# Attention's maxima pass: the mask added on VectorE in four add-and-max instructions per bank instead of by a matmul

## The chip, the cores and the metric

The kernel runs on one core of one Trainium2 chip. The metric is the device time of one execution in microseconds; the median of three runs before the change is 475.4 us (475.13 to 475.6). Matrix work runs on TensorE (PE in the profile, PEld for its weight loads), elementwise and reduction work on VectorE (DVE), activations and copies on ScalarE (ACT), a share of preparation on GpSimd (POOL), and most DMAs are issued by SyncE (SP). The engines run their queues in order and meet by semaphores.

## The reference, cut to what matters

Two transformer layers over 8 sequences of 128 rows and 512 columns. Layer 0 is an autocorrelation attention and a low-rank feed-forward, layer 1 a masked grouped attention and a mixture of experts. The change lies in the attention of layer 1:

```
query = q @ w_q.T ; key = k @ w_k.T ; value = v @ w_v.T      # 32 heads in 8 groups of 4, head size 16
scores = einsum('bghnd,bgsd->bghns', query, key) / D_HEAD ** 0.5
scores = where(mask, scores, finfo.min)                       # one mask of 128 x 128 for all sequences
attention = softmax(scores, axis=-1)
out = einsum('bghns,bgsd->bghnd', attention, value)
```

The softmax needs, for each query row and head, the maximum of the scores over the keys that the mask leaves.

## The kernel before, in words

The attention takes two passes over the scores of each sequence b. The first pass (`scores_for_max` on TensorE, `row_maxima` on VectorE) only finds the maxima. The second pass (`scores_less_max`) computes the scores again in the turned layout, with the maxima subtracted inside the matmul and the mask added by a matmul, and ScalarE takes the exponential (L792); `attend` multiplies with the values.

The first pass has 8 banks per sequence, 64 in all, which the text numbers (b,n). One bank of PSUM holds 128 query rows by 512 columns: two heads by two groups by 128 keys. Before the change TensorE fills it by three matmuls: a bf16 matmul of the identity with `never` (the mask as 0 or -2^127), repeated four times over 512 columns, and then two matmuls `bank<-kst,qst` of 256 columns each that add the scores. VectorE takes four maxima by one `reduce_max` over the bank (L1023) into four columns of `mx`. The mask matmul of the second pass (`never[:, 1]`) is another one and stays.

Order of the work. All queues are written out by hand. For sequence 0 the eight banks are made inside the last feed-forward of layer 0 (iteration b = B-2), in two banks of PSUM in turn (0 and 3), with key, query and value projections (`ahead_mm`, `LAST_TURN`) between them; VectorE does the matching `row_maxima` and `ahead_low` items. Then the first three banks of sequence 1 follow. From there on a loop of 64 steps s (8 per sequence) runs on TensorE: `turned_maxima` (only where the eight maxima of a sequence are done, L1435), `scores_less_max(s)`, `attend(s - 2)`, in some steps projections of a later sequence, transposes and output projections, in sequences 4 to 7 a part of the experts (`experts_between`), and last `scores_for_max` of the bank that lies MAX_AHEAD = 3 steps ahead of the next sequence. Nearly all of these banks use one and the same PSUM bank, RING, so the next one waits for `row_max`, that is for VectorE to have read the one before. `turned_maxima` waits for the eighth. VectorE takes the maxima at the head of each step and then does the step's other items (`ahead_low`, `attended`, `choose_experts`, `add_experts`, `turned_gated_low`), in order; ScalarE's copies feed those. The `mx` columns go through a transpose, ScalarE, VectorE (L1028) and a DMA into the rows that the second pass reads.

In the profile all plain matmuls have line L1224, all transposes of a full tile L1234, all VectorE "low part" subtractions L842.

Of the kernel before, what the change touches and what calls it, by code (L numbers as in the profile page):

```python
# [11 lines left out]
ALU = mybir.AluOpType  # L12
# [4 lines left out]
P = 128  # L17
# [65 lines left out]
def flamingo_kernel(nc, x, ctx_in, mask, mask_t, gates, w_base, lora_a, lora_b, lora_w, bias, wq, wk, wv, wo,  # L83
                    moe_a, moe_b, w_router, mats, parity, out):
    with ExitStack() as st:
# [206 lines left out]
        def max_bank(b, n):  # L292

            if b == 0:
                return bank[:, MAX_FIRST[n % 2], :]
            return bank[:, AV_BANK[1] if (b, n) == (1, 1) else RING, :]
# [526 lines left out]
        def _(dve):  # L823
# [194 lines left out]
            def row_maxima(b, n):  # L1018
                half, r = n % 2, n // 2
                dve.wait_ge(score_mm, MAX_BANKS * b + n + 1)  # L1020
                if n == 0 and b >= 2:
                    dve.wait_ge(mT_mm, b - 1)
                v.reduce_max(mx[:, b % 2, :, r, 2 * half:2 * half + 2].rearrange("p e j -> p j e"),  # L1023
                             max_bank(b, n).rearrange("p (j e s) -> p j e s", j=2, e=2), AX).then_inc(row_max, 1)

            def maxima_low(b):
                dve.wait_ge(mT_high, b + 1)
# [192 lines left out]
        def _(pe):  # L1220
# [186 lines left out]
            def scores_for_max(b, n):  # L1407

                half, r, k = n % 2, n // 2, b % HELD
                o = max_bank(b, n)  # L1410
                if n % 2 == 0:
                    pe.wait_ge(stacked[r % 2][k], 192 * (b // HELD) + (192 if r >= 2 or b < HELD else 96))
                if b == 0:
                    if n == 0:
                        pe.wait_ge(v_set, 3)
                    elif n == 1:
                        pe.wait_ge(exp_c, C * B)
                    else:
                        pe.wait_ge(row_max, n - 1)
                elif n == 0:  # L1420
                    pe.wait_ge(mT_low, b)
                elif (b, n) == (1, 1):
                    pe.wait_ge(v_set, 4)
                else:
                    pe.wait_ge(row_max, MAX_BANKS * b + n)
                mm(o, ident_bf[:], never[:, 0, :].unsqueeze(1).broadcast_to([P, 4, S]), stop=False)
                for jl in (0, 1):
                    j = 2 * half + jl
                    last = mm(o[:, jl * 256:(jl + 1) * 256], qst[0:TOP_ROW, k, r, j * P:(j + 1) * P],
                              kst[0:TOP_ROW, k, r, :, :], False, jl == 1)  # L1430
                last.then_inc(score_mm, 1)

            def turned_maxima(b):
# [247 lines left out]
```

## Time and profile before

| | |
|---|---|
| median of 3 runs | 475.4 us (475.13 to 475.6) |
| the profiled execution | 475.4 us, of which the span of instructions is 473.3 us |
| TensorE matmul busy | 424.9 us, 90% |
| VectorE busy | 268.4 us, 57% |
| ScalarE, GpSimd busy | 138.6 us, 127.8 us |
| mean granted TensorE clock | 0.982 of full speed |
| mask matmuls `bank<-never,ident_bf` of both passes | 128, of which 64 in the first pass |
| reductions L1023 | 64, 43.6 us busy |

The profile is one execution of the program. Busy time of TensorE is modelled and its matmuls overlap, so a duration of one is longer than its share of the engine; the distance between starts is the better measure. A timeline row gives the start in us from the span's start, the duration in us, the engine, the line, the operation and how many of them the row merges; a bracket gives the idle time of that engine ahead of it and what ended it.

### The profile page before, as it was taken

How to read it: one execution, taken by the hardware profiler on the slowest of the kernel's cores; microseconds unless marked ns; L12 is line 12 of the kernel's file. 1: busy time of each engine (PE TensorE's matmuls, PEld its weight loads, DVE VectorE, ACT ScalarE, POOL GpSimd, SP SyncE). 2: the span in 40 equal slices, each digit the busy share in tenths (PEclk: the TensorE clock that was granted, in tenths of full speed). 3: DMA queues.
4: the chain of work that ended last, by engine and by line, in shares of the span. 5: the costliest groups of instructions: out<-in, count | busy, mean ns of one | idle time of the engine just before them, and what ended most of it. 6: DMA issues, size and time to landing. Idle time of an engine off the chain costs nothing.

```text
span 473.3 us, 6831 instructions
## 1 busy us (share of the span) xinstructions
PE 424.9 (90%) x2352; PEld 331.1 (70%) x2352; DVE 268.4 (57%) x801; ACT 138.6 (29%) x278; POOL 127.8 (27%) x168
## 2 busy tenths in 40 slices
PE   5687988976889897899989999998999999899996
PEld 2444544434589786798878897786877888678884
DVE  3779999997774845524544346344454243454542
ACT  3443354421334313322332222131231231111110
POOL 2564653744562306788400000000000000000000
PEclk9989999997999998999999999999999999999999
DMA  6795212100113436554622041100200000000001
GB/s 204 231 374 169 63 46 82 30 0 1 32 69 102 151 118 212 176 155 132 197 68 78 27 150 42 54 27 28 74 0 26 0 24 0 24 1 1 22 24 44
DMA packets 21986, 38.54 MB, mean 81 GB/s; under 512 B 5801, under 2 KB 9641, under 8 KB 21057
## 3 DMA queue, kind: packets, MB, share of 16 engines
q1 hardware_dynamic: 19888, 31.10, 20.5%
q0 software_dynamic: 1776, 6.95, 4.3%
q8 instruction: 19, 0.31, 0.3%
q14 instruction: 15, 0.11, 0.1%
q10 hardware_dynamic: 288, 0.07, 0.1%
HBM read 25.29 MB, written 8.39 MB: 71 GB/s over the span
## 4 chain that ended last, share of the span: by engine, by line
PE 61%; DVE 24%; issue 6%; SPq 3%; DMA 3%; ACT 2%; POOL 1%; DVEq 0%; ACTq 0%; POOLq 0%
PE bank L1224 56%; PE bank L1234 3%; SPq L417 2%; DVE mx L1023 2%; DVE less L887 2%; DVE delay_terms L916 2%; DVE less L874 2%; DVE wts L899 2%; DVE expc L890 1%; DVE vsum L893 1%; DVE top L881 1%; DVE top L871 1%; DVE X L921 1%; DVE delay_terms L908 1%; DVE bn L854 1%
## 5 line engine op out<-in xcount | busy, mean ns | idle before, releaser
L1023 DVE TENSOR_REDUCE mx<-bank 128x4 f32<-128x512 f32 x64 | 43.6, 688 | 52.7 <-PE bank L1224 52.5
L1224 PEld LDWEIGHTS bank<-vx,ET 128*128 128x128 f32 x512 | 67.3, 192 | 4.4
L1224 PE MATMUL bank<-vx,ET 128*128 128x119 f32 x512 | 67.0, 272 | 0.0
L792 ACT ACTIVATE ET<-bank 128x512 f32<-128x512 f32 x64 | 38.2, 596 | 85.0 <-PE bank L1224 85.0
L499 POOL TENSOR_TENSOR var_eps<-mv,eps 128x1 f32<-128x1 f32 x8 | 1.5, 189 | 198.7 <-DVE mv L838 198.7
L1224 PE MATMUL bank<-never,ident_bf 128*128 128x512 bf16 x128 | 50.3, 393 | 4.7 <-DVE mx L1023 3.8
L1224 PE MATMUL bank<-MA,qp 128*128 128x512 f32 x192 | 50.7, 411 | 1.7 <-DVE X L1112 1.7
L1224 PE MATMUL bank<-MB,WQ 128*128 128x512 f32 x192 | 48.7, 402 | 1.7 <-DVE WQ L842 1.5
L1224 PEld LDWEIGHTS bank<-MA,qp 128*128 128x128 f32 x192 | 35.7, 194 | 9.3 <-DVE X L1112 2.5
L1224 PEld LDWEIGHTS bank<-MB,WQ 128*128 128x128 f32 x192 | 35.0, 188 | 10.2 <-DVE WQ L842 3.0
L1224 PE MATMUL bank<-qst,kst 100*128 100x512 f32 x64 | 37.8, 591 | 0.0
L1224 PE MATMUL bank<-kst,qst 96*128 96x256 f32 x128 | 37.7, 381 | 0.0
L842 DVE TENSOR_TENSOR qp<-bank,qp 128x256 fp32r<-128x256 f32 (+1 forms) x24 | 11.6, 510 | 38.9 <-ACT qp L615 38.9
L1224 PE MATMUL bank<-delay_terms,M 128*128 128x512 f32 x64 | 28.9, 594 | 0.7 <-DVE delay_terms L908 0.7
L1224 PEld LDWEIGHTS bank<-kst,qst 96*128 96x128 f32 x128 | 25.3, 197 | 2.0
L615 ACT ACTIVATE qp<-bank 128x256 fp32r<-128x256 f32 (+1 forms) x24 | 10.0, 453 | 56.3 <-PE bank L1224 28.4
L499 POOL TENSOR_TENSOR var_eps<-stats,eps 128x1 f32<-128x1 f32 x24 | 5.2, 218 | 76.4 <-DVE stats L838 62.6
L1224 PE MATMUL bank<-xq,WQ 128*128 128x256 f32 x192 | 24.4, 284 | 1.3 <-DVE xq L842 1.3
L1224 PE MATMUL bank<-WO,aT 128*128 128x512 f32 x96 | 25.4, 401 | 0.0
L1224 PE MATMUL bank<-W0p,xT 128*128 128x512 f32 x96 | 25.2, 411 | 0.0
L1224 PEld LDWEIGHTS bank<-never,ident_bf 128*128 128x128 bf16 x128 | 12.7, 99 | 16.9 <-issue 12.9
L1224 PEld LDWEIGHTS bank<-xq,WQ 128*128 128x128 f32 x192 | 23.3, 188 | 1.4 <-DVE xq L842 1.4
(148 smaller groups left out, 736.5 us busy)
## 6 DMA issues: line engine op xcount, KB each, us to landing
qst<-q_turn SPq DMA_DIRECT2D x96, 64.0 KB, 2.0
ctx_s<-in_ctx SPq DMA_DIRECT2D x16, 256.0 KB, 2.9
q_turn<-qp SPq DMA_DIRECT2D x4, 1024.0 KB, 4.1
kst<-k_turn SPq DMA_DIRECT2D x96, 32.0 KB, 1.8
X<-in_x SPq DMA_DIRECT2D x8, 256.0 KB, 3.9
spectra<-spectra SPq DMA_DIRECT2D x16, 128.0 KB, 2.4
k_turn<-kp SPq DMA_DIRECT2D x4, 512.0 KB, 3.5
raw<-in_moe_a POOLq DMA_DIRECT2D x8, 256.0 KB, 3.6
```

What stands on the lines that cost most here:

```text
L417: sp.dma_start(kst[32 * slot:32 * slot + 32, b % HELD, r, :, :].rearrange("p e n -> p (e n)").bitcast(F32), k_turn[b // 2 % 2].rearrange(" ...
L499: g.tensor_tensor(var_eps[:, bass.ds(b, 1)], row_stats(p, b, u)[:, 1:2], eps[:], ALU.add).then_inc(eps_added[p], 1)
L615: return a.activation(dst, src, ACT.Copy)
L792: a.activation(ET[:, s % 4, :, :], bank[:, LESS_RING[s % 2], :], ACT.Exp, scale=DH ** -0.5).then_inc(probs, 1)
L842: return v.tensor_tensor(dst, whole, high.bitcast(F32), ALU.subtract)
L874: v.match_replace(less[:, 0, c, 0:S], top16[:, u, c, 0:8], corr[:, c, :], TAKEN).then_inc(less8, 1)
L887: v.match_replace(less[:, 1, c, :], top16[:, u, c, 8:16], less[:, 0, c, :], TAKEN).then_inc(picked, 1)
L899: v.tensor_tensor(wts[:], expc[:], vsum[:, u, 1, :].unsqueeze(2).broadcast_to([P, C, S]), ALU.mult).then_inc(w_built, 1)
L916: v.tensor_tensor(delay_terms[:, 2 + n, :], bank[:, ODD_BANK, :], Cs[b % SETS], ALU.mult).then_inc(odd_prod, 1)
L1023: v.reduce_max(mx[:, b % 2, :, r, 2 * half:2 * half + 2].rearrange("p e j -> p j e"), max_bank(b, n).rearrange("p (j e s) -> p j e s", j=2 ...
L1224: return t.matmul(o, l, r, start=start, stop=stop)
L1234: last = t.transpose(o[:, c * P:(c + 1) * P], src[:, c * P:(c + 1) * P], ident)
```

## The change

VectorE's one reduction per bank becomes four `tensor_tensor_reduce`, one for each head and group. Each reads 128 columns of the bank, adds the bf16 mask from SBUF, writes the sums back into the same columns of the bank, and writes the maximum of them, started from STAND_IN, into one column of `mx`. Only the last of the four signals `row_max`. On TensorE the mask matmul of this pass goes, and the two score matmuls start their halves of the bank themselves. Waits, banks and order stay as they are.

```diff
@@ row_maxima (VectorE)
                 dve.wait_ge(score_mm, MAX_BANKS * b + n + 1)
                 if n == 0 and b >= 2:
                     dve.wait_ge(mT_mm, b - 1)
-                v.reduce_max(mx[:, b % 2, :, r, 2 * half:2 * half + 2].rearrange("p e j -> p j e"),
-                             max_bank(b, n).rearrange("p (j e s) -> p j e s", j=2, e=2), AX).then_inc(row_max, 1)
+                for jl in (0, 1):
+                    for e in (0, 1):
+                        at, j = (2 * jl + e) * S, 2 * half + jl
+                        last = v.tensor_tensor_reduce(max_bank(b, n)[:, at:at + S], max_bank(b, n)[:, at:at + S], never[:, 0, :],
+                                                      1.0, STAND_IN, ALU.add, ALU.max, mx[:, b % 2, e, r, j:j + 1])
+                last.then_inc(row_max, 1)
@@ scores_for_max (TensorE)
-                mm(o, ident_bf[:], never[:, 0, :].unsqueeze(1).broadcast_to([P, 4, S]), stop=False)
                 for jl in (0, 1):
                     j = 2 * half + jl
                     last = mm(o[:, jl * 256:(jl + 1) * 256], qst[0:TOP_ROW, k, r, j * P:(j + 1) * P],
-                              kst[0:TOP_ROW, k, r, :, :], False, jl == 1)
+                              kst[0:TOP_ROW, k, r, :, :])
                 last.then_inc(score_mm, 1)
```

## Rows read from the trace of the kernel before

**Rows 1.** The page: busy time, and the chain that ended last.

```profile
PE 424.9 (90%) x2352; PEld 331.1 (70%) x2352; DVE 268.4 (57%) x801; ACT 138.6 (29%) x278; POOL 127.8 (27%) x168
PE 61%; DVE 24%; issue 6%; SPq 3%; DMA 3%; ACT 2%; POOL 1%; DVEq 0%; ACTq 0%; POOLq 0%
```

**Rows 2.** Busy time by stretch: window, length, engines, granted clock, DMA share, GB/s.

```profile
176.00:184.00 8.00, 5.55 (x26) 4.12 (x25) 4.12 (x9) 1.75 (x3) 2.85 (x6) 0.79 0.52 186
184.00:249.00 65.00, 60.19 (x433) 53.87 (x432) 30.46 (x59) 21.74 (x42) 38.86 (x48) 1.00 0.49 152
```

**Rows 3.** Line L1023's own row, then waits: us in total, times, longest.

```profile
L1023 DVE TENSOR_REDUCE mx<-bank x64: 658/692/694, 162.5 to 360.3; 128x4 f32<-128x512 f32 x64
...
PE bank L1435 <- DVE mx L1023: 7.1, 7, 1.6
...
PE bank L1224 <- DVE mx L1023: 3.8, 6, 2.1
```

**Rows 4.** Timeline, a bank whose maxima are done long before the next.

```profile
206.86 0.38 PE L1224 MATMUL bank<-never,ident_bf 128*128 128x512 bf16 x1 [0.41 <-DVE mx L1023]
...
206.88 0.59 PE L1224 MATMUL bank<-kst,qst 96*128 96x256 f32 x2
...
207.31 0.39 PE L1224 MATMUL bank<-never,ident_bf 128*128 128x512 bf16 x1
...
207.50 0.69 DVE L1023 TENSOR_REDUCE mx<-bank 128x4 f32<-128x512 f32 x1 [0.80 <-PE bank L1224]
...
208.59 3.10 PE L1224 MATMUL bank<-xq,WQ 128*128 128x256 f32 x24
...
211.53 0.39 PE L1224 MATMUL bank<-never,ident_bf 128*128 128x512 bf16 x1
```

**Rows 5.** Timeline of VectorE in layer 0: its operations of 128 columns from PSUM.

```profile
62.13 0.67 DVE L871 MAX8 top<-bank 128x8 f32<-128x128 f32 x3
...
63.11 0.08 DVE L874 MATCH_VALUE_LOAD less<-top,bank 128x8 f32 x1
63.18 0.28 DVE L874 MATCH_REPLACE8 less<-top,bank 128x128 f32<-128x128 f32 x1
63.38 0.08 DVE L874 MATCH_VALUE_LOAD less<-top,bank 128x8 f32 x1
```

**Rows 6.** Timeline, maxima behind another VectorE item, just ahead of rows 4.

```profile
205.35 0.76 DVE L842 TENSOR_TENSOR qp<-bank,qp 128x256 fp32r<-128x256 f32 x2 [4.20 <-ACT qp L615]
...
206.03 0.68 DVE L1023 TENSOR_REDUCE mx<-bank 128x4 f32<-128x512 f32 x1
```

**Rows 7.** Timeline, the eighth bank of a sequence and the transpose of its maxima.

```profile
217.68 0.69 DVE L1023 TENSOR_REDUCE mx<-bank 128x4 f32<-128x512 f32 x1 [0.17 <-PE bank L1224]
...
218.43 0.28 PE L1435 MATMUL bank<-ident,mx 128*32 128x128 f32 x1 [0.79 <-DVE mx L1023]
```

**Rows 8.** Timeline, a bank in a short step, and the next bank's start.

```profile
228.32 0.69 DVE L1023 TENSOR_REDUCE mx<-bank 128x4 f32<-128x512 f32 x1 [0.52 <-PE bank L1224]
...
229.48 0.38 PE L1224 MATMUL bank<-never,ident_bf 128*128 128x512 bf16 x1
```

**Rows 9.** Timeline, TensorE waiting for VectorE items that follow maxima among the experts.

```profile
309.94 1.23 PEld L1224 LDWEIGHTS bank<-MB,WQ 128*128 128x128 f32 x6 [0.21 <-DVE WQ L842]
...
321.07 1.66 PE L1224 MATMUL bank<-MA,qp 128*128 128x512 f32 x6 [0.84 <-DVE X L1112]
```

**Rows 10.** Timeline of the crowded banks: sequence 0, and the start of sequence 1.

```profile
162.49 1.26 DVE L1023 TENSOR_REDUCE mx<-bank 128x4 f32<-128x512 f32 x2
...
163.81 0.39 PE L1224 MATMUL bank<-never,ident_bf 128*128 128x512 bf16 x1
...
166.03 0.39 PE L1224 MATMUL bank<-never,ident_bf 128*128 128x512 bf16 x1
...
177.83 1.26 DVE L1023 TENSOR_REDUCE mx<-bank 128x4 f32<-128x512 f32 x2
...
179.23 0.38 PE L1224 MATMUL bank<-never,ident_bf 128*128 128x512 bf16 x1 [2.13 <-DVE mx L1023]
```

## The prediction

> **What bounds the kernel now.** I read the page first. TensorE is busy for 90% of the span and VectorE for 57%, and the chain that ended last is 61% TensorE and 24% VectorE [rows 1]. That alone would make every matmul removed a gain and VectorE's extra work free. The busy time by stretch says nearly the same of the attention loop: between 184 and 249 us TensorE is busy for 60.2 of 65 us and VectorE for 30.5 [rows 2]. The waits are what shows the limit: the transpose of the maxima waits for VectorE's reduction 7 times for 7.1 us, the matmuls of L1224 6 times for 3.8 us [rows 3]. The first pass works in one PSUM bank, so each bank is a round trip: TensorE fills, VectorE reads, TensorE may fill again. So I went through the timeline bank by bank and noted for all 64 when the maxima start, when they end and when TensorE next wants them. What matters is not VectorE's load but, at each bank, the time between the end of the maxima and TensorE's need.
>
> **What TensorE saves.** From a mask matmul to the next one, with two score matmuls of 256 columns in between, it takes 207.31 - 206.86 = 0.45 us. Matmuls of 256 columns follow each other by (3.10 - 0.27) / 23 = 0.12 us, 0.27 being about one duration [rows 4], so two are 0.24 and the mask matmul is 0.21 us of the engine. Its bf16 weight load goes with it; it lies beside other matmuls and I give it nothing. 64 x 0.21 = 13.4 us is the most that this part can give. The second score matmul's result is seen by VectorE 0.62 us after the first score matmul's start (207.50 - 206.88) [rows 4]; without the mask matmul of the bank, everything that follows starts 0.21 us earlier.
>
> **What VectorE pays.** Now a bank costs one instruction of 0.69 us [rows 3]; two in a row take 1.26 us [rows 10], so it occupies 0.6. The new instruction is in no row. Bounds per bank come from the rows of 128 columns out of PSUM. From below: three MAX8 take 0.67 us; with the last at 0.28, as long as the other long record there, they follow each other by 0.20, and four are 3 x 0.20 + 0.28 = 0.87 us. In the middle: MATCH_REPLACE8 comes as a pair of a short record (0.08) and a long one (0.28), and the pairs follow each other by 63.38 - 63.11 = 0.27 [rows 5]; four pairs are 3 x 0.27 + 0.35 = 1.16. From above: nothing overlaps, 4 x (0.28 + 0.08) = 1.44. A gain is excluded, as four instructions stream the same 512 columns with four fixed costs in place of one. I take the middle: each new instruction has two results, the sums and a single column with the maximum, and the pair is the row with a long and a short record per call. P is the time by which the maxima end later, counted from their start: 0.18, 0.47 or 0.75 us. Extra busy time is at the middle 64 x (4 x 0.27 - 0.6) = 31 us, most of it in VectorE's idle time.
>
> The Trainium skill speaks against this change twice, on its page "VectorE: DVE Perf Modes". Under "Two Vector instructions with no wait between them" it says that an operation that also writes out its accumulator is two instructions, the main one and an accumulator read; that would be the pair, and the sum below with P = 0.47. Under "The TRN2 errata" it advises tiles of 512 elements or more, since small ones pay the fixed latency each time, and gives (N + 151) / 0.96 ns for an fp32 tensor_tensor; an estimate from it is 291 ns for 128 columns, and the rows' 0.28 agrees. Four of these without any overlap would be 1.16 us, the same sum.
>
> **The sum over the banks.** First the 54 banks from (1,2) on, by what follows the maxima.
>
> - Free banks, 21. The maxima end long before TensorE comes back, as at 207.50 + 0.69 = 208.19 against 211.53 [rows 4]; in the others there are at least 0.8 us. The mask matmul's time is gained whole: 21 x -0.21 = -4.4 us in all three cases.
> - Banks behind another item, 11. The maxima wait not for the scores but for VectorE itself, held by an item that came from ScalarE: the query part runs from 205.35 to 206.11, the maxima to 206.71, and the next bank starts at 206.86 after a wait of 0.41 us [rows 4, 6]. Earlier scores help nothing here, and the longer maxima are paid whole: +P each, +5.2 us at the middle (+2.0, +8.3).
> - Banks that TensorE waits for directly or through one more item, 12. Six are scores, maxima, and at once the transpose (or the next bank), after a wait of 0.79 [rows 7]. In four the gated rows' low part, in two the experts' sum, follows the maxima on VectorE, and TensorE waits for that; these are the resumptions at 309.94 and 321.07 and their like in other sequences [rows 9]. Each costs P - 0.21: 12 x 0.26 = +3.1 us (-0.4, +6.5). The two of the experts' sum hide a second bank's saving each, which I count as nothing.
> - Banks with 0.3 to 0.5 us to spare, 8, such as 228.32 + 0.69 = 229.01 against 229.48 [rows 8]. About 0.1 of it is the semaphore's way. Five start with the scores and three behind an item; together -0.3 us at the middle (-1.5, +2.0).
>
> 21 + 11 + 12 + 8 = 52, and the two hidden ones make 54. Sum: -4.4 + 5.2 + 3.1 - 0.3 = +3.6 us (low -4.3, high +12.4).
>
> Then the ten crowded banks. In sequence 0 VectorE takes them in pairs right behind one another, from 162.49 on [rows 10], with other items between. At the middle the first two end at 163.65 and 164.73, so the fourth bank, at 163.81 before, starts at about 164.8; its value projection and the sixth bank follow, the sixth waits for the fourth's maxima (the query's low part, then two banks: 167.5) and starts at 167.6 instead of 166.03. The query projection carries that to the last pair, and the transpose of sequence 0's maxima comes 1.55 us late. After the last feed-forward the pair at 177.83 ends 0.98 us later than its 1.26, and TensorE, which already waits 2.13 us there [rows 10], waits on. That makes +2.5 us. The same working with the short instruction gives +0.2 and with the long one +5.0.
>
> Total: +3.6 + 2.5 = +6.1 us at the middle; -4.3 + 0.2 = -4.1 at the low end; +12.4 + 5.0 = +17.4 at the high end. The profiled execution is 475.4 us, 2.1 of them outside its span, and equals the median of the three runs, so the sum is added to it: 481.5, 471.3 and 492.8 us.
>
> Nothing moves past another queue and no wait is added. Behind the longer maxima stand VectorE's low parts, and behind those the DMAs of queries and maxima, which are issued sequences ahead of their use; if that cover is gone, the delay is again at most P per bank.
>
> **Rivals.**
>
> - The new instructions overlap like MAX8. Then the maxima end only 0.18 us later, less than the 0.21 saved, and the time is 471.3 us: faster. The place is every bank that TensorE waits for. It decides from about 1.0 us per bank (P = 0.31), where the classes cancel; between 0.97 and 1.03 nothing would be measured. For it speaks that L1023 and MAX8 both overlap their successors by 0.08; against it the column that has to be written out each time.
> - The maximum's write-out waits for the pipeline and nothing overlaps: 1.44 us per bank, 492.8 us. For it speaks that the second result depends on the last element of the first; against it that the pair of rows 5 overlaps.
> - VectorE's idle time hides all of it: 475.4 - 13.4 = 462 us. The busy shares of rows 1 speak for it, the waits of rows 3 against it.
> - The clock. Between 176 and 184 us the mean granted clock is 0.79 [rows 2], behind the idle stretch that ended at 179.23. That is a mixture of full speed and half (1.2 GHz). The idle stretch grows by about 1 us; were the slow stretch to double, it would add 8 x 0.21 = 1.7 us to whichever case holds, 483.2 at the middle.
>
> **How the numbers follow.** The middle case (1.05 to 1.3 us per bank, clock rival included) has a chance of 0.53, the one without overlap 0.17, the MAX8 case 0.17, the cancelling one 0.08, the fully hidden one 0.05. Faster 0.22, within 0.2% 0.08, slower 0.70; 0.2% is about what a measurement of this kernel can tell from no change. The forecast is 481.5 us. The range of 470.5 to 490 takes in the MAX8 case and most of the case without overlap.
>
> **What would show it.** In the changed profile: the time from the first to the end of the fourth new record of a bank (0.87, 1.16 or 1.44 us), and whether there is a short record behind each; the distance from a score matmul to its maxima, 0.41 instead of 0.62; the wait of the transpose for the maxima, more than 7.1 us in 7; many more waits of L1224 for L1023's new line; free banks 0.21 us shorter; the transpose of sequence 0's maxima 1.55 us later. The prediction is wrong if a bank takes under 1.0 us, or if the banks behind other items don't hold TensorE.

## The result, and the profile after

The changed kernel takes 485.35 us, the median of 4 runs (483.13 to 486.18), against 475.5 us (475.13 to 476.42) for the kernel before: a ratio of 1.0197, 95% interval 1.0157 to 1.0236. It is slower by 9.9 us, where 6.1 us were forecast. The same kernel run again with other experiments gave 484.21 us, 1.019 (1.0123 to 1.0256). The profiled execution took 486.18 us with a span of 484.1 and a mean granted clock of 0.968, against 0.982 before.

From the page of the changed kernel, to hold against [rows 1]: busy time, the chain by engine, and three groups of its costliest instructions (busy us, mean ns | idle time just before, and who ended it).

```profile
PE 420.0 (87%) x2288; PEld 330.5 (68%) x2288; DVE 292.8 (60%) x1249; ACT 138.6 (29%) x278; POOL 127.6 (26%) x168
...
PE 60%; DVE 28%; issue 5%; ACT 3%; POOL 1%; DMA 1%; SPq 0%; DVEq 0%; ACTq 0%
...
L1026 DVE CUSTOM_DVE_ANT_0 bank<-bank,never 128x128 f32<-128x128 f32 x256 | 66.4, 323 | 40.5 <-PE bank L1228 40.3
...
L1228 PE MATMUL bank<-kst,qst 96*128 96x256 f32 x128 | 29.2, 315 | 13.0 <-DVE mx L1026 12.6
...
L1026 DVE DVE_READ_ACCUMULATOR2_ANT mx<- 128x1 f32 x256 | 36.3, 142 | 0.0
```

TensorE is busy for 4.9 us less, VectorE for 24 more, and VectorE's part of the chain went from 24% to 28%. Each new instruction shows as two records, a long one that adds and compares and an accumulator read of 142 ns that writes the maximum. The waits say where that landed (answering to [rows 3]):

```profile
PE bank L1228 <- DVE mx L1026: 12.6, 15, 3.4
...
PE bank L1438 <- DVE mx L1026: 10.6, 8, 2.2
```

The wait of a bank for the maxima of the one before grew from 3.8 us in 6 to 12.6 in 15, the wait of the transpose from 7.1 in 7 to 10.6 in 8: together +12.3 us.

The timeline around the bank of [rows 4] and [rows 6], the same step, some 10 us later in the span:

```profile
214.86 0.76 DVE L842 TENSOR_TENSOR qp<-bank,qp 128x256 fp32r<-128x256 f32 x2 [3.80 <-ACT qp L615]
...
215.53 0.29 DVE L1026 CUSTOM_DVE_ANT_0 bank<-bank,never 128x128 f32<-128x128 f32 x1
215.74 0.14 DVE L1026 DVE_READ_ACCUMULATOR2_ANT mx<- 128x1 f32 x1
215.74 0.33 DVE L1026 CUSTOM_DVE_ANT_0 bank<-bank,never 128x128 f32<-128x128 f32 x1
215.98 0.14 DVE L1026 DVE_READ_ACCUMULATOR2_ANT mx<- 128x1 f32 x1
...
216.48 0.14 DVE L1026 DVE_READ_ACCUMULATOR2_ANT mx<- 128x1 f32 x1
216.74 0.30 PEld L1228 LDWEIGHTS bank<-kst,qst 96*128 96x128 f32 x2 [1.21 <-issue]
...
216.77 0.47 PE L1228 MATMUL bank<-kst,qst 96*128 96x256 f32 x2 [1.05 <-DVE mx L1026]
...
217.28 0.30 DVE L1026 CUSTOM_DVE_ANT_0 bank<-bank,never 128x128 f32<-128x128 f32 x1 [0.65 <-PE bank L1228]
...
221.29 0.40 PE L1228 MATMUL bank<-kst,qst 96*128 96x256 f32 x2
```

Four things are to be read here. The bank takes 216.48 + 0.14 - 215.53 = 1.09 us on VectorE where one reduction took 0.69, so P, the time by which the maxima end later, is 0.40. The instructions follow each other by 0.21 to 0.25 us (215.53, 215.74, 215.98, 216.23). This bank is one behind another item: the query's low part ends at about 215.6, and TensorE's wait for the maxima went from 0.41 to 1.05 us, with no help from earlier scores. And from the bank's first matmul to the maxima there are 217.28 - 216.77 = 0.51 us, against 207.50 - 206.86 = 0.64 before, so 0.13 less. The bank that starts at 216.77 is free: TensorE does not wait for its maxima at 221.29, and the step between the two took 4.52 us against 211.53 - 206.86 = 4.67 before.

### The profile page after: what moved, and what is told of

Its sections match the earlier page's. It is cut to its first block, busy times and chain, and to the rows that moved or that the text cites. A ratio compares the mean times of both kernels' runs of the same rounds, so it can differ in the third digit from the quotient of the medians.

```text
span 484.1 us, 7151 instructions
## 1 busy us (share of the span) xinstructions
PE 420.0 (87%) x2288; PEld 330.5 (68%) x2288; DVE 292.8 (60%) x1249; ACT 138.6 (29%) x278; POOL 127.6 (26%) x168
## 4 chain that ended last, share of the span: by engine, by line
PE 60%; DVE 28%; issue 5%; ACT 3%; POOL 1%; DMA 1%; SPq 0%; DVEq 0%; ACTq 0%
PE bank L1228 56%; DVE bank L1026 5%; PE bank L1238 3%; DVE mx L1026 2%; DVE less L887 2%; DVE delay_terms L916 2%; DVE expc L890 1%; DVE qp L842 1%; DVE wts L899 1%; DVE less L874 1%; ACT qp L615 1%; DVE vsum L893 1%; DVE top L881 1%; DVE WQ L842 1%; DVE delay_terms L908 1%
## 5 line engine op out<-in xcount | busy, mean ns | idle before, releaser
L1026 DVE CUSTOM_DVE_ANT_0 bank<-bank,never 128x128 f32<-128x128 f32 x256 | 66.4, 323 | 40.5 <-PE bank L1228 40.3
L1228 PEld LDWEIGHTS bank<-vx,ET 128*128 128x128 f32 x512 | 67.5, 192 | 4.4
L1228 PE MATMUL bank<-vx,ET 128*128 128x119 f32 x512 | 67.4, 273 | 0.0
L1228 PE MATMUL bank<-MB,WQ 128*128 128x512 f32 x192 | 48.7, 402 | 3.1 <-DVE WQ L842 3.1
L1228 PE MATMUL bank<-MA,qp 128*128 128x512 f32 x192 | 49.1, 401 | 2.7 <-DVE X L1116 2.6
L1228 PEld LDWEIGHTS bank<-MB,WQ 128*128 128x128 f32 x192 | 35.0, 188 | 11.7 <-DVE WQ L842 4.5
L1228 PEld LDWEIGHTS bank<-MA,qp 128*128 128x128 f32 x192 | 34.6, 188 | 9.7 <-DVE X L1116 3.4
L1228 PE MATMUL bank<-kst,qst 96*128 96x256 f32 x128 | 29.2, 315 | 13.0 <-DVE mx L1026 12.6
L1228 PE MATMUL bank<-qst,kst 100*128 100x512 f32 x64 | 38.0, 594 | 0.0
L1026 DVE DVE_READ_ACCUMULATOR2_ANT mx<- 128x1 f32 x256 | 36.3, 142 | 0.0
L1228 PEld LDWEIGHTS bank<-kst,qst 96*128 96x128 f32 x128 | 21.3, 197 | 19.0 <-issue 12.9
L1228 PE MATMUL bank<-delay_terms,M 128*128 128x512 f32 x64 | 29.7, 608 | 0.0
L1228 PE MATMUL bank<-xq,WQ 128*128 128x256 f32 x192 | 25.5, 292 | 1.3 <-DVE xq L842 1.3
L1228 PE MATMUL bank<-WO,aT 128*128 128x512 f32 x96 | 25.6, 403 | 0.0
L1228 PE MATMUL bank<-never,ident_bf 128*128 128x512 bf16 x64 | 25.5, 399 | 0.0
L1228 PEld LDWEIGHTS bank<-xq,WQ 128*128 128x128 f32 x192 | 24.5, 198 | 1.4 <-DVE xq L842 1.4
L1228 PE MATMUL bank<-W0p,xT 128*128 128x512 f32 x96 | 25.4, 414 | 0.0
```

The lines of the kernel that those rows point to most:

```text
L1026: last = v.tensor_tensor_reduce(max_bank(b, n)[:, at:at + S], max_bank(b, n)[:, at:at + S], never[:, 0, :], 1.0, STAND_IN, ALU.add, ALU.ma ...
L1228: return t.matmul(o, l, r, start=start, stop=stop)
```

## Where the 10 us are

I cut both spans at the first bank of the pass and at the transpose of the last sequence's maxima. Busy time by stretch (window, length, then PE, PEld, DVE, ACT and POOL, the granted clock, the DMA share and GB/s), before:

```profile
0.00:161.70 161.70, 133.09 (x565) 82.58 (x566) 128.61 (x432) 64.94 (x133) 79.42 (x97) 0.97 0.34 110
161.70:361.00 199.30, 186.65 (x1233) 161.68 (x1233) 93.66 (x222) 53.52 (x104) 44.68 (x61) 0.99 0.30 94
361.00:473.30 112.30, 105.13 (x555) 86.83 (x555) 46.15 (x149) 20.10 (x41) 3.69 (x10) 0.98 0.05 17
```

and after:

```profile
0.00:165.00 165.00, 135.43 (x565) 84.91 (x565) 128.14 (x430) 64.94 (x133) 79.28 (x97) 0.95 0.33 108
165.00:373.40 208.40, 181.04 (x1170) 159.90 (x1171) 118.47 (x671) 53.52 (x104) 44.61 (x61) 0.97 0.28 90
373.40:484.10 110.70, 103.56 (x555) 85.66 (x555) 46.15 (x149) 20.10 (x41) 3.69 (x10) 1.00 0.05 18
```

The pass is 9.1 us longer: TensorE's busy time falls by 5.6 and its idle time grows from 12.65 to 27.36. Layer 0 is 3.3 us longer and the tail 1.6 shorter, though no instruction of either changed. Of those 3.3 us, 2.4 are one wait for GpSimd (`corr_terms`), 1.5 us before and 3.9 here. It moves from one profile to the next whatever the kernel: 2.3 us in the second profile of this same kernel, 1.0 in the one called r2 below and 4.1 in r4, which have the new instructions too. The first bank came anywhere from 159.2 to 165.4 us in the 14 profiles of this case. The kernels with the new instructions are found at both ends of that range (159.7 in r2, 165.4 in f1). The tail is 112.3 us in the second profile of the changed kernel, as before. So neither end is an effect of the change, and the pass is what has to be explained.

I measured every step from the start of one bank's first matmul to the next in both timelines (for the eighth bank, to the transpose) and summed by the prediction's classes:

| class | banks | forecast, us | measured, us |
|---|---|---|---|
| free | 21 | -4.4 | -4.0 |
| behind another item | 11 | +5.2 | +4.6 |
| waited for directly or through one item (and 2 hidden behind them) | 12 (+2) | +3.1 (0) | +1.2 (+0.7) |
| with 0.3 to 0.5 us to spare | 8 | -0.3 | +0.2 |
| crowded | 10 | +2.5 | +3.6 |
| stretches from a transpose to the next bank | | 0 | +2.7 |
| sum | | +6.1 | +9.0 |

The stretches behind the transposes were not in the forecast at all. There the clock fell. The timeline of the changed kernel around one transpose:

```profile
251.37 0.28 PE L1438 MATMUL bank<-ident,mx 128*32 128x128 f32 x1 [2.19 <-DVE mx L1026]
...
252.93 2.91 PE L1228 MATMUL bank<-cT,WK 128*128 128x256 f32 x12
```

the same matmuls in the kernel before:

```profile
242.07 1.66 PE L1224 MATMUL bank<-cT,WK 128*128 128x256 f32 x12
```

and the windows of the changed kernel (columns as above):

```profile
200.00:204.00 4.00, 4.00 (x23) 3.92 (x24) 1.00 (x2) 0.86 (x2) 3.54 (x4) 0.67 0.46 154
...
252.00:254.00 2.00, 2.00 (x14) 2.00 (x13) 0.73 (x2) 0.60 (x1) 0.00 (x0) 0.64 0.02 4
254.00:256.00 2.00, 2.00 (x10) 1.97 (x10) 0.00 (x0) 0.13 (x1) 0.00 (x0) 0.51 0.06 14
256.00:258.00 2.00, 2.00 (x11) 1.63 (x10) 1.25 (x5) 0.71 (x2) 0.00 (x0) 1.00 0.32 88
```

TensorE waited 2.19 us for the maxima, and after that the granted clock was 0.64 and 0.51 (half speed, 1.2 GHz, for nearly all of 252.5 to 256) before it was 1.00 again. The twelve matmuls `bank<-cT,WK` take 2.91 us there and 1.66 us at full clock. Two such stretches, at 200 and at 251.4, hold +1.2 and +1.5 us. The crowded banks have a third: a group of 24 query matmuls that takes 3.0 to 3.1 us at full clock [rows 4] takes 4.17 us, and the same number 3.01 us right behind it. The step from 170.88, the bank ahead of it, to 175.48 is 4.60 us against 3.31 before, so this stretch is worth +1.3.

```profile
171.47 4.17 PE L1228 MATMUL bank<-xq,WQ 128*128 128x256 f32 x24
...
175.95 3.01 PE L1228 MATMUL bank<-xq,WQ 128*128 128x256 f32 x24
```

A wait of that length is not always followed by half clock, and a shorter one sometimes is. In the second profile of the changed kernel (a2) the transpose at 201.0 came after a wait of 2.18 us and the clock stayed full; in the kernel e7 below, the one at 228.4 came after a wait of 1.17 us and the clock fell. Their windows, a2 and e7:

```profile
201.00:205.00 4.00, 3.96 (x31) 3.77 (x32) 0.74 (x3) 1.74 (x5) 3.13 (x4) 1.00 0.52 157
```

```profile
228.40:232.40 4.00, 4.00 (x16) 3.53 (x17) 0.28 (x1) 0.86 (x2) 3.32 (x6) 0.57 0.25 73
```

The times of single executions say what such stretches cost. The kernel before ran 33 times beside the kernels of the experiments; its times go from 472.48 us at a mean granted clock of 0.988 to 479.92 at 0.971, and a straight line through all 33 gives 3.0 us for each 0.01 of clock. The median clock of these 33 is 0.982, that of the changed kernel's 8 executions 0.968. An estimate from these figures is that some 4 of the change's 9 to 10 us go with the clock.

## The experiments

My theory was the prediction's: a bank is a round trip, and its length decides. Against it stood, first, that the number of instructions or the load on VectorE does it (a busier VectorE holds up its other items), and second, after the first look at the clock, that TensorE's idle time costs more than itself. Ratios are against the kernel before on the same chip, with a 95% interval.

### e1: no mask in this pass at all, one reduction as before

Only the gain of the change. The mask is left out of the first pass and, through a zero `never`, of the second.

```diff
-v.tensor_scalar(never[:], mask_u8[:], 0.0, TAKEN, ALU.is_equal, ALU.mult).then_inc(ready_bf, 1)
+v.tensor_scalar(never[:], mask_u8[:], 0.0, 0.0, ALU.is_equal, ALU.mult).then_inc(ready_bf, 1)
...
-mm(o, ident_bf[:], never[:, 0, :].unsqueeze(1).broadcast_to([P, 4, S]), stop=False)
...
-              kst[0:TOP_ROW, k, r, :, :], False, jl == 1)
+              kst[0:TOP_ROW, k, r, :, :])
```

> The matmul part of the change alone: no mask matmul in the first pass, one reduction of 0.69 us per bank as before. The mask is left out of the computation altogether (never is filled with zeros), so the time is that of the same kernel with the mask matmuls of the second pass adding zeros. Theory 1 (bank by bank, as in the prediction, with P = 0): the 21 free banks give 4.4 us, the 12 direct ones 2.5, five banks with time to spare 1.0, the 11 behind another item nothing, the crowded ones about 0.5: 475.4 - 8.4 = 467 us. Rival (the clock decides): the saving leaves idle time at the waits, TensorE's granted clock falls below the 0.982 of before and takes the saving back: 471 us or more, mean clock 0.975 or less. Rival (everything hidden, TensorE is all that counts): 462 us.

The median of the four executions is 467.84 us. One of them, the profiled one, took 473.44 us at a granted clock of 0.963; the other three took 466.33 to 468.98 us at 0.977 to 0.981, with a median of 466.7, and the ratio goes by these: 0.9829 (0.9758 to 0.99). So 8.3 us are gained (475.01 - 466.7), not the 13.4 that the mask matmuls occupy. That is the 467 of the bank-by-bank working; the rivals' 462 and 471 us both lie outside the interval. The profile's pass is 196.3 us, and TensorE's busy time in it is 180.78 us, almost the 181.04 of the changed kernel. So the difference between these two profiles, 12.1 us of the pass, is idle time.

```profile
PE bank L1434 <- DVE mx L1023: 7.5, 7, 1.8
...
PE bank L1224 <- DVE mx L1023: 5.7, 8, 2.6
```

Both waits are longer than before (7.1 and 3.8): where VectorE set the pace, TensorE now only waits for it longer. By classes: free -4.1, direct -2.6, behind another item +0.3, where the working had -4.4, -2.5 and 0.

### e2: the new instructions, with the mask matmul kept

Only the cost. Matmul and VectorE each add half of the mask's value, so the sum is the same.

```diff
+for w in (0, 1):
+    last = v.tensor_scalar(never[:, w, :], mask_u8[:, w, :], 0.0, TAKEN / (2 - w), ALU.is_equal, ALU.mult)
+last.then_inc(ready_bf, 1)
...
+mm(o, ident_bf[:], never[:, 0, :].unsqueeze(1).broadcast_to([P, 4, S]), stop=False)
```

> The VectorE part of the change alone: four add-and-max instructions per bank, and the mask matmul stays (each adds half of the mask, so that the sum is the same). Theory 1 (bank by bank, maxima 0.38 us later than before): against the changed kernel the free banks lose the 4.4 us again, the 12 direct ones 2.5, the ones with time to spare about 1: 485.4 + 8 = 493 us. Rival (the clock): the changed kernel loses several us because TensorE idles and its clock falls; with the mask matmuls TensorE idles less, so the mean clock goes back from 0.968 towards 0.98 and the time is 488 us or less.

488.53 us, 1.0279 (1.0217 to 1.0341). Against the changed kernel it has 64 matmuls of 0.21 us more and costs 3.2 us more, where the classes without a clock give 7.5 to 8. It lies between the two expectations, close to the clock's. The pass is 213.2 us, and its steps show both parts. Against the changed kernel's profile the free banks cost 3.9 us more, the direct ones 3.0 and those with time to spare 1.1, together the 8 us of the classes. But one of the two slow stretches behind transposes is gone (-1.5), and in the crowded banks the slow query group too (-1.7). The granted clock of its four executions is 0.976 to 0.979, that of the changed kernel's first four 0.964 to 0.968.

### e3: add and maximum as two instructions over the whole bank

Half as many instructions as the change, but each over all 512 columns.

```diff
+v.tensor_tensor(max_bank(b, n).rearrange("p (k s) -> p k s", k=4), max_bank(b, n).rearrange("p (k s) -> p k s", k=4),
+                never[:, 0, :].unsqueeze(1).broadcast_to([P, 4, S]), ALU.add).then_inc(masked, 1)
+dve.wait_ge(masked, MAX_BANKS * b + n + 1)
 v.reduce_max(mx[:, b % 2, :, r, 2 * half:2 * half + 2].rearrange("p e j -> p j e"),
...
-mm(o, ident_bf[:], never[:, 0, :].unsqueeze(1).broadcast_to([P, 4, S]), stop=False)
```

> The mask added by one tensor_tensor over the whole bank, then the one reduction over it, with a semaphore between: two instructions of 512 columns instead of four of 128 with their accumulator reads. No mask matmul. The maxima should end about 0.72 us later than before the change (0.69 + 0.05 + 0.69 against 0.69), where the changed kernel's end 0.38 us later. Theory 1 (each 0.1 us of P costs 3.5 us over the pass): 485.4 + 12 = 497 us. Rival (number of instructions on VectorE counts, not the length of the round trip): 192 fewer records than the changed kernel, so faster than its 485 us.

499.58 us, 1.0489 (1.0405 to 1.0574). The timeline and the waits:

```profile
208.16 0.69 DVE L1023 TENSOR_TENSOR bank<-bank,never 128x512 f32<-128x512 f32 x1
...
208.88 0.69 DVE L1026 TENSOR_REDUCE mx<-bank 128x4 f32<-128x512 f32 x1
```

```profile
PE bank L1227 <- DVE mx L1026: 19.3, 22, 4.1
...
PE bank L1437 <- DVE mx L1026: 13.5, 8, 2.5
```

A bank takes 208.88 + 0.69 - 208.16 = 1.41 us, P is 0.72, and the time is near what that length says: 499.6 us, where 3.5 us for each 0.1 of P gave 497. The number of instructions, as a cause by itself, falls: fewer of them are slower.

### e5: five one-element memsets ahead of the signal

Meant as e1 with a longer round trip from many small instructions (mask left out, as in e1).

```diff
-             max_bank(b, n).rearrange("p (j e s) -> p j e s", j=2, e=2), AX).then_inc(row_max, 1)
+             max_bank(b, n).rearrange("p (j e s) -> p j e s", j=2, e=2), AX)
+for _ in range(5):
+    last = v.memset(spare[:, bass.ds(next(spares), 1)], 0.0)
+last.then_inc(row_max, 1)
```

> Like e1 (mask left out, no mask matmul, one reduction per bank), but the reduction is followed by five memsets of one element, and only the last signals the bank read: the round trip is about 0.3 us longer with the same occupancy of VectorE. Theory 1: about 0.08 us less of P than the changed kernel, so 485.4 - 3 = 482 us, and 12 us or more above e1. Rival (the clock decides and the round trip little): within 4 us of e1. The 320 extra VectorE instructions also test whether a longer program slows layer 0, whose work is unchanged: the changed kernel reaches its first bank 3.3 us later than the kernel before.

470.06 us, 0.9883 (0.9814 to 0.9952). By its number this is the rival's case, within 4 us of e1, but the run does not test it, since the filler was no filler:

```profile
203.60 0.09 DVE L1028 MEMSET spare<- 128x1 bf16 x5
```

Five memsets take 0.09 us together, so the round trip hardly grew, and neither did the time. The run says only that 320 more instructions on VectorE cost 3.4 us over e1's 466.7 at most if they are short.

### f1: the changed kernel with the second pass's mask matmul issued twice

TensorE gets 64 matmuls of 0.21 us back, away from the round trip, to see whether filling it brings the clock back.

```diff
+mm(o, ident_bf[:], never[:, 1, :].unsqueeze(1).broadcast_to([P, HPG, S]))
 mm(o, ident_bf[:], never[:, 1, :].unsqueeze(1).broadcast_to([P, HPG, S]), stop=False)
```

> The changed kernel with one idle matmul more per step: the second pass's mask matmul is issued twice (the first is overwritten). It lies outside the round trip of the first pass. Theory 1 (round trip alone): it is hidden in the steps where TensorE waits for maxima later in the step and paid in the others: about 42 of 64 x 0.21 = 8.8 us, 485.4 + 8.8 = 494 us. Theory 2 (the change also costs clock, because TensorE idles): a busier TensorE keeps its clock, mean 0.975 or more instead of 0.967, and 3 to 5 us come back: 490 us or less.

490.18 us, 1.0314 (1.0267 to 1.036), 4.8 to 6.0 us above the changed kernel (485.35 and 484.21) for 13.4 us of matmuls. Part of them fell into the waits: L1228's for the maxima went from 12.6 us in 15 to 9.3 in 13. The time came out where the clock theory had it. The clock of its profile is 0.969, not the 0.975 that this theory wanted, but the four executions have 0.969 to 0.979, with a median of 0.976, against 0.968 over the changed kernel's eight. Step by step against the changed kernel's profile, the free banks cost 4.5 us more and those with time to spare 1.5, while the stretches behind the transposes cost 1.5 less: both waits of 2.18 us were followed by full clock here (1.00 from 202.6 to 206.6 us). So matmuls there are cheap, in part because they fall into waits, and in part because less of the span runs at half clock; that the added matmuls keep the clock up fits, but one profile with two such waits doesn't show it.

### a2: the changed kernel again

> The changed kernel again, on this chip, beside the next three, and for a second profile of it. 485 us (483 to 486.5). Theory 1 (round trip plus clock): from the first bank to the transpose of the last sequence's maxima 208 us again, with the same steps of the banks to 0.05 us where the clock is full, and slow stretches behind long waits of TensorE. If the 3.3 us by which layer 0 was longer in its first profile belong to the change, they come again; if they are of the execution, the first bank starts anywhere between 161.7 and 165.

484.21 us, 1.019 (1.0123 to 1.0256). In its profile the steps from bank to bank agree with those of the first to about 0.05 us, but for bank (0,1) and those at half clock. And the slow stretches are not the same ones: +1.5 us behind the transpose at 251.1 as in the first profile, another +1.6 behind the one at 281.3, which came after a wait of only 1.20 us, and none behind the one at 201.0. In the crowded banks and just behind them the clock was 0.57 from 168 to 176 and again from 186 to 194 us, and the query group took 5.32 us, 2.3 more than at full clock. The mean clock in the pass was 0.95.

### r1 and r2: the transpose of the maxima moved behind the step's own work

TensorE's first matmuls of a step, `scores_less_max(s)` and `attend(s - 2)`, need nothing of the new maxima. The transpose stood ahead of them and made the whole queue wait. Both kernels move it, r1 the kernel before and r2 the changed one. TensorE, and likewise ScalarE with `minus_maxima` behind the exponential:

```diff
-                    if max_turn(s) is not None:
-                        turned_maxima(max_turn(s))
                     scores_less_max(s)
...
                         attend(s - 2)
+                    if max_turn(s) is not None:
+                        turned_maxima(max_turn(s))
```

> The same move in the kernel before the change, where these waits are 7.1 us: 475.4 - 7 = 468.5 us. Rival (the waits move): 473 us or more. If theory 1 holds for both, the change costs about 4 us in place of 10 once these waits are filled.

> The changed kernel with the transpose of the maxima moved behind the second-pass scores and the attention of its step, on TensorE and (behind the exponential) on ScalarE. Seven waits of TensorE for the eighth bank's maxima (10.4 us together in the changed kernel) are filled with 1.5 us of work each and vanish, and so do the slow stretches of the clock that followed two of them (2.7 us): 485.4 - 10.4 - 2.7 = 472 us. Rival (the waits move to the next wait for maxima, since VectorE's queue is behind): 481 us or more.

r1: 468.73 us, 0.9848 (0.9805 to 0.9891). r2: 473.63 us, 0.9957 (0.9927 to 0.9987). The waits of r1, then of r2:

```profile
PE bank L1224 <- DVE mx L1023: 3.9, 6, 2.1
...
PE bank L1435 <- DVE mx L1023: 0.4, 2, 0.2
```

```profile
PE bank L1228 <- DVE mx L1026: 13.2, 15, 3.4
...
PE bank L1438 <- DVE mx L1026: 1.9, 3, 0.8
```

In the kernel before, 6.7 us of the transpose's wait go and 6.5 us of the time (475.25 - 468.73). In the changed one, against a2 beside it, 8.4 us of the wait go (10.3 to 1.9) and 10.6 of the time (484.21 - 473.63). The granted clock is 0.977 in the median of r2's ten executions and 0.970 in that of a2's four; the profiles themselves, at 0.982 and 0.961, are r2's fastest execution and a2's slowest. The change costs 4.9 us on top of this order, about half of its 9.0 to 9.9. The windows of the pass in r1 and r2 say the same, 194.6 and 200.0 us:

```profile
159.20:353.80 194.60, 187.60 (x1244) 162.90 (x1245) 94.15 (x223) 54.05 (x105) 44.86 (x61) 0.99 0.31 96
```

```profile
159.70:359.70 200.00, 180.21 (x1180) 159.69 (x1181) 118.61 (x671) 53.97 (x105) 45.00 (x61) 0.97 0.30 94
```

### r3 and r4: in steps with projections the maxima come first too

What still waits are the banks behind another item. Both kernels (r3 from r1, r4 from r2) take the maxima ahead of the low parts in steps that have them, instead of behind them at the next step's head:

```diff
-if s and max_ahead(s - 1):
+if s and max_ahead(s - 1) and not ahead_items((s - 1) // GROUPS, (s - 1) % GROUPS):
     row_maxima(*max_ahead(s - 1))
...
+if ahead_items(b, gr):
+    row_maxima(*max_ahead(s))
 for item in ahead_items(b, gr):
```

> The same order in the kernel before the change (with the late transpose, as r1). Only 1 to 2 us of waits for maxima are left there: 468.7 - 1.5 = 467 us. Rival (low parts late): 469 us or more.

> The changed kernel with the late transpose (as r2), and in the steps with a projection VectorE takes the bank's maxima ahead of the projection's low part instead of behind it. Theory 1: the banks behind another item, which cost the change 4.7 us, become like the free ones; TensorE no longer waits there: 473.6 - 5 = 468.5 us. Rival (the low parts come 1.1 us later and their users, the next projection and the DMAs, wait instead): 473 us or more.

r3: 467.18 us, 0.9827 (0.9799 to 0.9855). r4: 468.22 us, 0.9842 (0.9791 to 0.9894). The waits of r3, then of r4:

```profile
PE bank L1226 <- DVE mx L1023: 3.1, 3, 2.1
```

```profile
PE bank L1230 <- DVE mx L1026: 6.7, 6, 3.4
...
PE bank L1440 <- DVE mx L1026: 0.2, 1, 0.2
```

With both places out of the round trip the change costs 468.22 - 467.18 = 1.0 us, too little to be told from nothing here (466.31 to 470.26 against 466.59 to 467.46), though its instructions are the same as at 9.9. By the profiles, r4's banks behind another item take 1.1 us less than r3's, where they took 4.6 us more than before in the old order; the crowded banks, which neither move touches, still cost 4.0. r3 is the fastest version that computes the reference, 1.7% faster than the kernel before; the change in its turn adds nothing to it.

### e7 and e8: the same work on VectorE ahead of and behind the signal

Both start from e1 (mask left out) and give VectorE two reductions of 128 columns more per bank. Only the place of the signal differs.

e7:

```diff
-             max_bank(b, n).rearrange("p (j e s) -> p j e s", j=2, e=2), AX).then_inc(row_max, 1)
+             max_bank(b, n).rearrange("p (j e s) -> p j e s", j=2, e=2), AX)
+for _ in range(2):
+    last = v.reduce_max(spare[:, bass.ds(next(spares), 1)], ident, AX)
+last.then_inc(row_max, 1)
```

e8:

```diff
              max_bank(b, n).rearrange("p (j e s) -> p j e s", j=2, e=2), AX).then_inc(row_max, 1)
+for _ in range(2):
+    v.reduce_max(spare[:, bass.ds(next(spares), 1)], ident, AX)
```

> Like e1 (mask left out of the computation, no mask matmul, one reduction per bank), but two more reductions of 128 columns, from SBUF and of no use, come behind it, and the second of them signals the bank read. At 0.2 us from one to the next the signal comes 0.4 us later, as in the changed kernel, without any mask on VectorE and without accumulator reads. Theory 1 (the length of the round trip is what the change costs): as the changed kernel, 484 to 486 us. Rival (the new instruction itself, its two results or its writes into the bank cost something beside the time): at most 475 us. Unlike the memsets of e5, which took 0.01 us each, these have the length of 128 columns.

> The same two reductions behind the signal: VectorE is as busy as in e7, the bank is free as early as in e1. Mask left out as in e1. Theory 1 (round trip): near e1, 468 to 472 us. Rival (VectorE's occupancy): near e7, 480 us or more.

e7: 487.5 us, 1.0268 (1.0224 to 1.0312). Its timeline, and its waits:

```profile
215.28 0.68 DVE L1025 TENSOR_REDUCE mx<-bank 128x4 f32<-128x512 f32 x1
...
215.88 0.47 DVE L1028 TENSOR_REDUCE spare<-ident 128x1 f32<-128x128 f32 x2
...
216.50 0.47 PE L1229 MATMUL bank<-kst,qst 96*128 96x256 f32 x2 [1.02 <-DVE spare L1028]
```

```profile
PE bank L1229 <- DVE spare L1028: 12.2, 15, 3.4
...
PE bank L1439 <- DVE spare L1028: 10.4, 8, 2.2
```

The signal comes 215.88 + 0.47 - 215.28 = 1.07 us after the bank's start, as in the changed kernel, and the two waits are the changed kernel's (12.6 in 15, 10.6 in 8) almost to the digit. e8: 473.12 us, 0.995 (0.9918 to 0.9981), with waits of 7.6 us in 12 and 7.5 in 7. The same instructions cost 20.8 us over e1's 466.7 ahead of the signal and 6.4 behind it. So the delay of the signal is the cause and VectorE's load as such a small one, though not nothing: e8 lies 1 us above the interval that the round trip alone had given it. e7 is 2 to 3 us above the changed kernel at an equal round trip, and the profiles say where: each class of banks agrees with the changed kernel's to within 0.2 us, but the stretches from a transpose to the next bank are 3.1 us longer. They hold two more slow stretches, behind the transposes at 228.4 and 282.7 (clock 0.57 over the next 4 us at both). So the two kernels differ in little but the clock, and 3 us is what two stretches of it cost.

## Why the forecast held, and what was mis-sized

**The bottleneck: right.** TensorE's 87% and VectorE's 60% said nothing about the outcome; the single bank's round trip did. Over the four kernels without the mask matmul and with the old order the time follows it: P = 0 gives 466.7 us, 0.40 gives 485.4 (e7, at 0.38, gives 487.5), 0.72 gives 499.6. That is about 46 us per us of round trip; the forecast's classes had (492.8 - 471.3) / (0.75 - 0.18) = 38. r3 and r4 show the same from the other side: with the order changed so that TensorE seldom waits for the round trip, its length costs almost nothing.

**The pair of records: right, its length a little off.** The custom record and the accumulator read are the pair that was taken, and the pairs follow each other by 0.21 to 0.25 us where 0.27 was said; a bank takes 1.09 instead of 1.16 us and P is 0.40 instead of 0.47. This step alone would have made the forecast 1.6 us too high, 0.07 us in each of the 11 banks behind another item and the 12 direct ones. The Trainium skill, page "VectorE: DVE Perf Modes", section "Two Vector instructions with no wait between them", says that an operation which also writes out its accumulator is two instructions; the trace agrees, with 256 long records and 256 reads of 142 ns. Its section "The TRN2 errata" led to an estimate of 291 ns for one instruction of 128 columns. The long records, 323 ns in the mean and 270 to 340 each, are near it, but the distance from one to the next is at most 0.25 us, so the measurement decides against laying them end to end, even with a read in between.

**"Without the mask matmul of the bank, everything that follows starts 0.21 us earlier": this term was mis-sized.** It held nearly in full only where TensorE had not just waited. Counted from the bank's first matmul, the maxima started 0.64 us later before the change (207.50 - 206.86). In the changed kernel it is 0.44 us in most banks after no wait and 0.51 after one, so 0.20 and 0.13 are saved. A bank after no wait:

```profile
231.33 0.42 PEld L1228 LDWEIGHTS bank<-kst,qst 96*128 96x128 f32 x2
...
231.55 0.40 PE L1228 MATMUL bank<-kst,qst 96*128 96x256 f32 x2
...
231.99 0.30 DVE L1026 CUSTOM_DVE_ANT_0 bank<-bank,never 128x128 f32<-128x128 f32 x1 [2.39 <-PE bank L1228]
```

Here the score matmul's weights begin to load 0.22 us ahead of it, beside earlier matmuls; after the wait at 216.77 they begin 0.03 us ahead, and the two matmuls take 0.47 us instead of 0.40. Before the change the mask matmul ran while they loaded. The prediction gave nothing for the mask's own weight load, and did not ask what its matmul covered; that this is the missing 0.07 fits the rows, but no run held it alone. So the free banks gave 4.0 of 4.4 us, 0.19 each: six of the nine behind a wait gave 0.13 to 0.16, most of the others 0.19 to 0.24. Of the six banks with a transpose or the next bank at once behind their maxima, the one after a wait, (1,2), cost 0.26, as forecast, and the five others 0.18 to 0.24. The four banks behind gated low parts cost only +0.05 to +0.16, and the two with the experts' sum gained 0.22 each while the bank hidden behind each lost 0.35, which the forecast had at nothing. Class by class the direct banks cost less than half of their +3.1.

**The banks behind another item: right.** +4.6 us in 11 banks against +5.2; 11 x 0.40 = 4.4. The largest single term of the sum, and the one that a look at the busy shares would have missed.

**The clock, "it would add 8 x 0.21 = 1.7 us to whichever case holds": the step that failed.** It was held as a rival beside the sum, and for the one idle stretch in the crowded banks only. The trace shows three stretches at half clock behind longer waits, two behind transposes and one in the crowded banks: 1.2 + 1.5 + 1.3 = 4.0 us of the pass. The sum missed the pass by 3.0 us and the median by 3.9; without the three stretches the pass would be +5.0, a little less than the 6.1 forecast, as the smaller P has it. At the one place that the rival named, behind the wait that grew from 2.13 to 3.41 us, the slow stretch did not double in this profile (mean clock 0.57 from 180 to 184 us before, 0.72 from 186 to 192 after); in a2 it did. The banks ahead of these two transposes were in the forecast, as banks behind another item; that the waits of 1.56 us at the transposes would reach 2.19 and that TensorE would then run the next 3 to 4 us at half speed was not. With the waits of the transposes gone (r2) no slow stretch lay behind a transpose, though the one behind the wait of 3.41 us was longer (mean clock 0.57 from 182 to 190 us), and the gain was 2.2 us more than the wait removed. That the clock is the cause of the missing 3 us is shown by the three stretches, by e7, which differs from the changed kernel in little else, and by the times and clocks of single executions. What decides whether it falls behind a given wait stays open: the same transpose, with the same wait of 2.2 us, lost it in one profile of the changed kernel and kept it in the other.

**The crowded banks.** +3.6 us against +2.5, of which 1.3 are the slow query group; without it, +2.3, the working of the forecast. The transpose of sequence 0's maxima comes 2.7 us later counted from the first bank (179.19 - 164.97 against 173.16 - 161.68), where 1.55 was said, and 1.4 without the slow group.

**The rivals.** No overlap (492.8), overlap like MAX8 (471.3) and full hiding (462) are all excluded by the distance of 0.21 to 0.25 us between the pairs and by the waits. e1 shows besides that even a mask that costs nothing would not have given 462: it gives 466.7, as some 5 us of the matmuls' 13.4 lie where TensorE waits for VectorE anyway. The prediction says that its range, up to 490 us, takes in most of the case without overlap; that case's own time, 492.8, lies outside it.

## What to carry to other kernels

Where two engines pass one buffer back and forth, price an instruction by how much later its signal leaves, at each hand-over, and not by either engine's load: the same VectorE work cost 20.8 us ahead of the signal and 6.4 behind it. Before work is shifted from the filling engine to the reading one, look for work that can stand in the wait: two moves of independent work made the kernel before 1.7% faster and took the price of this change from 9.9 to 1.0 us. And a wait of TensorE can cost more than its length: behind some waits of 1.2 to 2.2 us, though not behind each, the next matmuls ran at half clock, at 1.2 to 1.6 us a time.

## What the runs showed of the hardware that was not expected

- Five memsets of one bf16 element on VectorE take 0.09 us together; they are no load. Two reductions of 128 columns from SBUF take 0.47.
- Four add-and-maximum instructions of 128 columns with an accumulator read each take 1.09 us, longer than one reduction over the same 512 columns (0.69), shorter than a whole-bank addition and a reduction with a wait between them (1.41).
- Behind a wait of TensorE of 2.19 us the granted clock was 0.64 and 0.51 for the next 4 us; twelve matmuls took 2.91 us there, 1.66 at full clock. The same wait (2.18 us) was followed by full clock at one transpose of a2 and at two of f1, and waits of 1.17 us by a clock of 0.57 at two transposes of e7.
- In the changed kernel VectorE's reading instruction starts 0.51 us after the bank's first matmul where TensorE had just waited and 0.44 us where the weights had begun to load 0.22 us ahead.
- The time until the first bank, through work that no kernel here changed, lay between 159.2 and 165.4 us from profile to profile, in part by a wait for GpSimd of 1.0 to 4.1 us. Differences of 2 or 3 us are therefore read from the pass alone.
